# Eight-core attention and expert layer: panel 0 made during the query projection, weight conversion spread out, a third row buffer, and half of the key tiles turned on TensorE

## What was changed

The order is made anew. Own tiles 0 to 7 and the eight key tiles of panel 0 are made first, alternating, in five staging buffers, and are turned by TensorE with an eviction by VectorE; eight of the 32 projection groups run among them, eight behind them, and the other 16 between the first eight jobs. Of the later panels' key tiles every second one is turned on TensorE, the others by DMA; own tiles 8 to 15 stay with the DMA. A third buffer for a panel's rows lies in the half of `Q` that is no longer needed. The matrix of the projection comes in four loads and takes the place of the output matrix, which is loaded after the projection. Conversions begin at job 2 and follow a rate for each panel, 80 in attention and 16 behind it; the 12 of the shared expert are gone: its f32 weights go straight into their buffers at the start of the second stage, and from there to DRAM. There the normalised rows have six buffers instead of three, and they are stored without the load of the shared weights ahead of them in the queue. The combination begins two items earlier. The new order function places `tp` (transposes) and `te` (their eviction) one job behind each unit.

```diff
-NCONV = NEX2 * WCOL // CVW
-NCONV_ATT = 92
+NCONV = NEXP * WCOL // CVW
+NCONV_ATT = 80
+UNITS = [("own", k) for k in range(4)]
+for _k in range(4):
+    UNITS += [("own", 4 + _k), ("key", 2 * _k), ("key", 2 * _k + 1)]
+NFRONT = len(UNITS)
+UNITS += [("own", _k) for _k in range(8, NSLOT)] + [("key", _k) for _k in range(PKT, NPANEL * PKT)]
+UIX = {use: n for n, use in enumerate(UNITS)}
+MADE = {1: (4, 11), 2: (17, 28), 3: (31, 40), 4: (44, 50), 5: (51, 56), 6: (57, 62), 7: (62, 67)}
+UNIT_JOB = [-1] * (NFRONT + 4) + [0, 1, 2, 3]
+UNIT_JOB += [MADE[p][0] + (MADE[p][1] - MADE[p][0]) * kt // (PKT - 1) for p in range(1, NPANEL) for kt in range(PKT)]
+CONV_RATE = {0: 1.2, 1: 1.5, 2: 1.5, 3: 1.25, 4: 1.0, 5: 0.75, 6: 0.5, 7: 0.0}
+ON_PE = [n < NFRONT or (UNITS[n][0] == "key" and UNITS[n][1] % 2 == 1) for n in range(NUNIT)]
+TURNS = [n for n in range(NUNIT) if ON_PE[n]]
+TURN_DMA = [n for n in range(NUNIT) if not ON_PE[n]]
...
+def load_order():
+    events = [((UNIT_JOB[n - 3] + 0.6 if n >= NFRONT + 3 else -2, 0, n), "load") for n in range(NUNIT)]
+    for n in TURN_DMA:
+        kind, k = UNITS[n]
+        free = FIRST[k // PKT - 1] if kind == "key" and k >= 2 * PKT else 0
+        events.append(((max(UNIT_JOB[n] + 0.5, free), 1, n), "turn"))
+    return [(what, at[2]) for at, what in sorted(events)]
...
+STGB = [n % 5 if n < NFRONT else n % 3 for n in range(NUNIT)]
+STGN = [STGB[:n + 1].count(STGB[n]) for n in range(NUNIT)]
+STGP = [max([q for q in range(n) if STGB[q] == STGB[n]], default=-1) for n in range(NUNIT)]
+QENG = ["A" if g < 16 or g % 2 == 0 else "V" for g in range(NQ)]
+QA = [QENG[:g].count("A") for g in range(NQ + 1)]
+QV = [QENG[:g].count("V") for g in range(NQ + 1)]
+VBUF = [0, 1, 0, 1, 2, 0, 1, 2]
...
+        def rows_free(w, k):
+            p = k // PKT
+            if VBUF[p] == 2 and p < 6:
+                w.wait_ge(qk_done, FIRST[3] + 2)
+            elif p >= 2:
+                last = max(q for q in range(p) if VBUF[q] == VBUF[p])
+                w.wait_ge(pv_done, FIRST[last + 1])
...
+            for q in range(4):
+                cols = slice(q * 2048, (q + 1) * 2048)
+                w.wait_ge(u_norm, 2 * q)
+                g.dma_start(QKB[:, cols], qk_img[:, cols]).then_inc(qkb_in[q], 16)
...
+                if (what, k) == ("q", NQ - 1):
+                    w.wait_ge(q_mm, NQ)
+                    g.dma_start(OVB[:, :], ov_img).then_inc(ovb_in, 16)
                 elif what == "qk":
-                    while c < NCONV_ATT and (c - 8) * len(JOBS) < (k + 1) * (NCONV_ATT - 8):
+                    due += CONV_RATE[JOBS[k][0]] if k >= 2 else 0.0
+                    while c < min(NCONV_ATT, int(due)):
                         w.wait_ge(qk_done, k + 1)
                         convert(g, c)
...
-            n, lo = (NEXP + c // 6) % NEX2, (c % 6) * CVW
+            n, lo = c // 6, (c % 6) * CVW
...
+            def tp(n):
+                w.wait_ge(o_tp, TURNS.index(n) + 1)
+                cols_free(w, n)
+                v.tensor_copy(unit_cols(n), b3(turn_out(n)[:, :], 128)).then_inc(o_ev, 1)
...
+            def tp(n):
+                w.wait_ge(u_norm, n + 1)
+                if n < NFRONT:
+                    w.wait_ge(o_ev, n - 1)
+                else:
+                    bank_free(w, ("tp", n))
+                for dch in range(8):
+                    ins = t.transpose(turn_out(n)[:, dch * 128:(dch + 1) * 128],
+                                      unit_row(n)[:, dch * 128:(dch + 1) * 128], IDB[:, :])
+                ins.then_inc(o_tp, 1)
...
-        XRL = WB1[:, 0:3 * D]
+        XRL = WB1[:, 6 * D:12 * D]
...
-            s.wait_ge(cv_done, 16 * 12)
-            for h in range(2):
-                n = NEXP + h
-                s.dma_start(WBS[h][:, 0:8192], wb13[n * 128:(n + 1) * 128, :]).then_inc(sw_in[h], 16)
-                s.dma_start(WBS[h][:, 8192:WCOL], wb2[n * 128:(n + 1) * 128, :]).then_inc(sw_in[h], 16)
             for m in range(NSLOT):
                 s.wait_ge(t_split, 2 * m + 1)
-                s.dma_start(xn_d[m * 128:(m + 1) * 128, :], xrow(m)).then_inc(xn_out[m % 3], 16)
+                s.dma_start(xn_d[m * 128:(m + 1) * 128, :], xrow(m)).then_inc(xn_out[m % 6], 16)
+            for h in range(2):
+                rows_of = slice((NEXP + h) * 128, (NEXP + h + 1) * 128)
+                s.wait_ge(s13_in[h], 16)
+                s.dma_start(wb13[rows_of, :], WBS[h][:, 0:8192]).then_inc(sh_out, 16)
+                s.wait_ge(s2_in[h], 16)
+                s.dma_start(wb2[rows_of, :], WBS[h][:, 8192:WCOL]).then_inc(sh_out, 16)
             for i in range(NTILE):
...
+            for h in range(2):
+                g.dma_start(WBS[h][:, 0:8192], w_img[NEXP + h][:, 0:8192]).then_inc(s13_in[h], 16)
+            for h in range(2):
+                g.dma_start(WBS[h][:, 8192:WCOL], w_img[NEXP + h][:, 8192:WCOL]).then_inc(s2_in[h], 16)
...
+                if i >= 2:
+                    w.wait_ge(sh_out, 64)
...
-                w.wait_ge(xn_out[0], 16 * 6)
-                w.wait_ge(xn_out[1], 16 * 5)
-                w.wait_ge(xn_out[2], 16 * 5)
-                w.wait_ge(t_hi, NSLOT)
...
-                if i >= NTILE + 7:
-                    combine(3 * (i - NTILE - 6))
+                if i >= NTILE + 5:
+                    combine(3 * (i - NTILE - 4))
```

More of the change, by code:

```diff
@@ L62, with finish_at @@
 NQ = 32
-NCONV = NEX2 * WCOL // CVW
-NCONV_ATT = 92
-def attention_order():
-    order = [("unit", u) for u in range(5)]
-    nu = 5
-    for g in range(NQ):
+NCONV = NEXP * WCOL // CVW
[13 more added lines that the diff above has]
+TURN_DMA = [n for n in range(NUNIT) if not ON_PE[n]]
+def finish_at(m):
+    return FIRST[m // 2] + m % 2 if m >= 2 else 14 + m
+def attention_order():
+    order = []
+    late = []
+    for n in range(NFRONT):
+        order.append(("unit", n))
+        if n % 2:
+            order.append(("pair", n - 1))
+            if n >= 3:
+                order += [("tp", n - 3), ("tp", n - 2)]
+        elif n >= 4:
+            order += [("te", n - 4), ("te", n - 3)]
+        order += late
+        late = []
+        if 6 <= n < 14:
+            order.append(("q", n - 6))
+            late.append(("qe", n - 6))
+    n = NFRONT
+    order += [("te", n - 4), ("te", n - 3), ("tp", n - 2), ("tp", n - 1), ("te", n - 2), ("te", n - 1)]
+    nu = NFRONT
+    for g in range(8, 16):
         order.append(("q", g))
-        while nu < 5 + (19 * (g + 1)) // NQ:
+        if g % 2:
             order.append(("unit", nu))
             nu += 1
+        order.append(("qe", g))
     def after(j):
         for m in range(NSLOT):
-            d = j - (FIRST[m // 2] + m % 2)
+            d = j - finish_at(m)
             if d == 3:
@@ L86, in after, with cols_job @@
                 order.append(("fov", m))
[L88 to L104, removed]
+    def cols_job(n):
+        p = UNITS[n][1] // PKT
+        return FIRST[p - 1] if p >= 2 else 0
+    turn = NFRONT
+    for j in range(len(JOBS)):
+        order.append(("qk", j))
+        if 1 <= j < 9:
+            order += [("q", 14 + 2 * j), ("qe", 14 + 2 * j)]
+        if j >= 1:
+            order += [("ll", j - 1), ("pt", j - 1)]
+        if j >= 2:
+            order.append(("pv", j - 2))
+        if 1 <= j < 9:
+            order += [("q", 15 + 2 * j), ("qe", 15 + 2 * j)]
+        while nu < NUNIT and UNIT_JOB[nu] <= j:
+            order.append(("unit", nu))
+            nu += 1
+        while turn < len(TURNS) and UNIT_JOB[TURNS[turn]] < j and cols_job(TURNS[turn]) <= j:
+            order += [("tp", TURNS[turn]), ("te", TURNS[turn])]
+            turn += 1
+        after(j)
     j = len(JOBS)
@@ L111, in attention_order @@
     return order
-ORDER = attention_order()
+def load_order():
[5 more added lines that the diff above has]
+    return [(what, at[2]) for at, what in sorted(events)]
+ORDER = attention_order()
+LOADS = load_order()
+BANK = [use for use in ORDER if use[0] in ("tp", "ftp") or (use[0] == "q" and use[1] >= 16)]
+BANK = [use for use in BANK if use[0] != "tp" or use[1] >= NFRONT]
+STGB = [n % 5 if n < NFRONT else n % 3 for n in range(NUNIT)]
[5 more added lines that the diff above has]
+VBUF = [0, 1, 0, 1, 2, 0, 1, 2]
 SUSERS = [(what, k) for what, k in ORDER if what in ("qk", "fov")]
@@ L183, in smc, with stg @@
             return SM[:, c:c + n]
[L185 to L189, removed]
+        def stg(n):
+            b = STGB[n]
+            return [STG[:, 0:D], STG[:, D:2 * D], STG[:, 2 * D:3 * D], XOWNF[:, :], XLNBF[:, :].bitcast(F32)][b]
         C_NM, C_LL = 0, 16
@@ L205, in build_program @@
         PTS = sb("PTS", [128, 3072], BF16, attn)
-        XLNT, QKB = KP[1], VP[1]
+        QKB = OVB
+        XLNT = ACC[:, 12 * D:16 * D].bitcast(BF16)
+        ROWS = ACC[:, 10 * D:12 * D].bitcast(BF16)
         FB, FT = XLNBF[:, 0:D], XLNBF[:, D:2 * D]
@@ L211, in build_program @@
         PSPT = ps("PSPT", [128, 1024], BF16, pan)
+        alias = contextlib.ExitStack()
+        PSQ = ps("PSQ", [128, 512], F32, alias)
```

(158 more changed lines are left out.)

67 lines of the change are left out of this document (23 added, 44 removed).

## What the kernel has to compute

```python
x = x + attn(_layernorm(x), qk, ov)
x = x + ffn(_layernorm(x), gate_w, w1, w2, w3, ws1, ws2, ws3)

# attn, x of 2 x 8192 x 1024, causal, one head
scores = einsum('bsd,de,bte->bst', x, qk, x) / 32
out = einsum('bst,btd,de->bse', softmax(causal(scores)), x, ov)

# ffn: 16 experts (2 of 4 groups, top 4), intermediate 512, and a shared expert of 1024
c = scatter(weights, indices)                  # from softmax(x @ gate_w.T)
a = silu(einsum('td,edi->tei', x, w1)) * einsum('td,edi->tei', x, w3)
y = einsum('tei,eid,te->td', a, w2, c)
z = silu(x @ ws1) * (x @ ws3) @ ws2
out = y + z
```

## Where the time went without the edit

| What | Value |
|---|---|
| median of 3 executions | 1678.03 us (1674.14 to 1686.22) |
| the profiled execution's own time, its span | 1685.25 us, 1683.8 us (core 4, the slowest; the cores lie between 1649.8 and 1683.8) |
| TensorE, VectorE, ScalarE, GpSimd busy | 80%, 47%, 33%, 23% of the span |
| TensorE busy, 0 to 168 us | 73.7 us, no instruction in the first 42 us |
| TensorE busy, 168 to 756 us | 533.3 us |
| first DMA of the second stage issued | 837.9 us |
| TensorE busy, 840 to 960 us | 59.2 us, none from 860 to 880 us |
| DMA engines busy, each stretch of 168 to 756 us | 0.92 to 1.05 of the time |
| 524 transposes of probabilities, 128x128, 168 to 756 us | 41.4 us of TensorE |
| TensorE waiting for turned own tiles | 73.6 us in 4 waits, longest 48.2 us |
| TensorE waiting for turned key tiles | 62.5 us in 5 waits, longest 28.1 us |
| VectorE copy of 128x1024 f32 from PSUM | 1.23 us |
| last instruction of the expert matmuls, end of the span | 1612.5 us, 1683.8 us |

### Profiler output for the unedited kernel

The page is one execution under the profiler, slowest core; times in us unless marked ns, Lnnn a source line. Parts: engine busy times, 40 slices in busy tenths (PEclk is TensorE's granted clock), DMA queues, the critical chain, the costliest instruction groups (busy, mean ns, idle before and its releaser), DMA issues. The chain is left out here.

```text
span 1683.7 us, 24317 instructions; the slowest of 8 cores (1649.8 to 1683.8 us)
## 1 busy us (share of the span) xinstructions
PE 1345.9 (80%) x7852; PEld 673.0 (40%) x7852; DVE 783.6 (47%) x1386; ACT 561.0 (33%) x942; POOL 380.1 (23%) x450
## 2 busy tenths in 40 slices
PE   0656998999979787657542599999999999999940
PEld 0222444444434333323221454455555555554420
DVE  1433543655636435344431368344443344432696
ACT  1444542544525335243432534111222111222210
POOL 0000000001000000000000101445555545543462
PEclk9988999999989898879765599999999999999975
DMA  9898999999998978898449933976968775878798
GB/s 182 172 179 171 163 143 109 150 158 131 153 137 154 155 101 152 108 165 147 95 114 184 139 57 131 333 225 211 308 207 267 284 211 154 278 227 301 272 320 307
DMA packets 171051, 313.86 MB, mean 186 GB/s; under 512 B 110448, under 2 KB 110960, under 8 KB 165040
## 3 DMA queue, kind: packets, MB, share of 16 engines
q0 software_dynamic: 57936, 188.74, 52.3%
q1 hardware_dynamic: 112992, 123.58, 31.3%
HBM read 490.10 MB, written 110.62 MB: 357 GB/s over the span
## 5 line engine op out<-in xcount | busy, mean ns | idle before, releaser
L563 PE MATMUL PS_PV<-VP,PTS 128*128 128x512 bf16 x1088 | 252.1, 385 | 0.0
L334 POOL DMA_DIRECT2D wb<-w_img x108 | 57.3, 532 | 718.6 <-PE PS_SE L542 304.2
L1056 DVE TENSOR_TENSOR SCR<-SIL,H 128x512 bf16<-128x512 f32 x95 | 65.2, 686 | 276.2 <-PE H L1280 276.2
L1280 PE MATMUL H<-WBS,SCR 128*128 128x512 bf16 x752 | 170.0, 379 | 1.8 <-ACT SCR L1124 1.8
L542 PE MATMUL PS_SO<-KP,Q 128*128 128x512 bf16 x664 | 154.9, 387 | 0.0
L563 PEld LDWEIGHTS PS_PV<-VP,PTS 128*128 128x128 bf16 x1088 | 105.1, 99 | 115.7 <-issue 7.2
L521 PE MATMUL PS_PV<-KP,VP 128*128 128x512 bf16 x256 | 67.5, 431 | 79.0 <-DMA KP<-VP 69.2
L345 DVE BATCH_NORM_STATS2 SM<-STG 128x6 f32<-128x512 f32 x80 | 55.1, 689 | 121.0 <-DMA STG<-x_seq 73.7
L391 DVE SCALAR_TENSOR_TENSOR ACC<-ACC,SM,PS_PV 128x1024 f32<-128x1024 f32 x56 | 71.7, 1280 | 83.2 <-PE PS_PV L563 82.9
L542 PE MATMUL PS_SE<-KP,Q 128*128 128x512 bf16 x424 | 106.7, 407 | 0.0
L1138 ACT ACTIVATE SIL<-H 128x512 f32<-128x512 f32 x95 | 56.8, 598 | 149.2 <-PE H L1280 149.2
(11 more groups left out here) (191 smaller groups left out, 2074.1 us busy)
## 6 DMA issues: line engine op xcount, KB each, us to landing
wb<-w_img POOLq DMA_DIRECT2D x108, 512.0 KB, 12.2
STG<-x_seq SPq DMA_DIRECT2D x64, 512.0 KB, 9.7
ys_d<-APRS SPq DMA_DIRECT2D x40, 512.0 KB, 6.0
ys_d<-XF SPq DMA_DIRECT2D x39, 512.0 KB, 6.1
STG<-x_own SPq DMA_DIRECT2D x16, 512.0 KB, 5.4
XOWNF<-x_own POOLq DMA_DIRECT2D x16, 512.0 KB, 7.6
out<-ACC SPq DMA_DIRECT2D x16, 512.0 KB, 8.1
WBS<-wb SPq DMA_DIRECT2D x2, 2048.0 KB, 20.0
```

Source lines behind the costliest of these rows:

```text
L334: g.dma_start(dst, src).then_inc(cv_done, 16)
L563: ins = t.matmul(PS_PV[:, half * 512:(half + 1) * 512], PTS[:, lo: lo + 128], vslice(p % 2, kt, half * 512, 512), start=(kt == 0), stop=(k ...
L1056: v.tensor_mul(two(AB, i, 512), sil(i), H3[i % 2][:, :]).then_inc(h_mul, 1)
L1280: ins = t.matmul(ps_h[:, :], two(XT, x, 1024)[:, dch * 128:(dch + 1) * 128], WB[b % 4][:, off + dch * 512: off + (dch + 1) * 512], start=( ...
```

## On the chip

Faster: a run takes 3.4% less time than it did.

The change made the kernel faster: a ratio of 0.9656 to the kernel before (95% interval 0.9595 to 0.9717), 1621.5 and 1622.4 us against 1679.5 us. The profiled execution took 1621.54 us, with a span of 1620.0 us on core 7; the other cores lie between 1573.2 and 1611.2 us. The forecast was 1565 us.

The account below looks back on a forecast made before the run. TensorE was taken as full in mid-attention and near its limit in expert matmuls, with holes elsewhere waiting for DMAs. Savings of 88 (attention), 25 (head) and 5 us (combination) gave 1678 - 118 = 1560, taken as 1565 us, range 1525 to 1615.

Parts of the forecast that it names:

- attention ends near 750 us: End of attention: with an earlier first job and 30 us of stalls it ends near 750 instead of 838 us, 88 us saved.
- a first job at about 85 us: Front of attention: the first job starts at about 85 us instead of 168 us, with 28 us of projection done before it.
- 612 + 22 us of TensorE work: Attention after the first job: 612 us of remaining TensorE work plus about 22 us for 28 later tiles turned there.
- 30 us of stalls: Attention after the first job: TensorE stalls allowed for in the forecast end near 750 us, 30 us.
- the sum of 1560 us: Whole kernel: 1678 us less 118 us of savings in attention, head and combination; 1565 us was then taken.
- DMA then has slack in attention: Attention: 44 of 80 transposing DMAs and 12 conversions go, some 45 us and 110 us of DMA time, leaving slack.
- The turns on TensorE: Attention: 28 later tiles turned on TensorE cost 0.7 to 0.9 us each, about 22 us; 16 more fall into the idle front.
- The head, forecast to give 25 us: Head of the second stage: stores wait 42.9 and 16.4 us behind shared weights; six buffers and another queue return perhaps 25 us.
- that other queue: Head of the second stage: stores on a queue apart from the shared weights, with six buffers, give back perhaps 25 us.
- The tail, forecast to give 5 us: End of the second stage: the earlier combination gives some 5 us.
- The strongest way to slower: In-order turns behind one PSUM bank and VectorE's evictions stop matmuls, and f32 weights block the head: about 1700 us; slower 0.03.
- The f32 weights, feared at 50 us: Head of the second stage, part of the way to slower: 12.6 MB of f32 weights block it for 50 us more.

## Looking back

### Why the prediction was right in direction and wrong in size

**The main cause of the measured 3.4%.** It is the second stage with its 12 conversions fewer, not the new attention. With the changed second stage on the old attention the kernel took 1630.3 us, a ratio of 0.9707; with the changed attention on the old second stage the ratio was 0.9897, 1% faster. Put on top of the changed second stage, the new attention took the ratio from 0.9707 to 0.9656, which the intervals do not tell apart. By medians over the cores the second stage alone gives 27.2 us in the attention, whose DMA engines it relieves (last exponent at 774.4 instead of 801.6 us), 29.4 us between the first normalisation and the first shared matmul (56.4 instead of 85.8 us) and 12.8 us in the tail (57.8 instead of 70.6 us). It loses 14.3 us in front of the first normalisation (56.2 instead of 41.9 us).

**The step that failed: attention ends near 750 us.** The prediction added up a first job at about 85 us, 612 + 22 us of TensorE work and 30 us of stalls, for which it gave no row. The first two terms held: the first exponent came at 78 us, and on the slowest core TensorE was busy for 594.8 us between 84 and 770 us and 28.2 us up to 810 us, 623 us in all. The stalls were mis-sized: 810 - 84 - 623 = 103 us instead of 30 us, so attention ended 60 us late, at 810 us. With 8 us less from the head and 8 us more from the tail (below), these 60 us are the difference between the sum of 1560 us and the measured 1622 us, but for 2 us. The busy times of the changed kernel by panel (0, 1, 2, 3, 4, 5 to 7, and the rest of attention; core 7; PE first after the length, then PEld, DVE, ACT, POOL, granted clock, DMA, GB/s) show where:

```profile
84.00:232.00 148.00, 133.26 (x711) 64.14 (x712) 62.45 (x111) 56.55 (x95) 8.84 (x17) 0.95 0.81 126
232.00:370.00 138.00, 120.73 (x682) 59.53 (x681) 69.94 (x127) 56.84 (x99) 12.97 (x25) 0.95 0.94 137
370.00:487.00 117.00, 100.50 (x561) 49.73 (x560) 58.30 (x109) 46.61 (x85) 11.26 (x22) 0.91 0.95 135
487.00:588.00 101.00, 82.73 (x462) 40.60 (x461) 54.59 (x106) 46.91 (x86) 7.38 (x15) 0.90 0.99 144
588.00:667.00 79.00, 71.23 (x404) 34.98 (x402) 50.86 (x100) 43.38 (x80) 5.23 (x10) 0.96 0.84 144
667.00:770.00 103.00, 86.32 (x485) 43.11 (x486) 57.86 (x114) 51.82 (x96) 3.17 (x6) 0.92 0.47 102
770.00:810.00 40.00, 28.16 (x150) 13.16 (x147) 16.79 (x26) 9.07 (x12) 1.79 (x4) 0.91 0.14 40
```

TensorE is idle for 15 to 18 us in each of panels 0 to 3, beside DMA engines at 0.81 to 0.99. In the kernel before (core 4), panels 1 and 2 had no such hole, panel 0 had 9 us and panel 3 had 14 us:

```profile
165.00:291.00 126.00, 117.28 (x627) 57.22 (x638) 58.64 (x106) 52.40 (x84) 10.88 (x22) 0.96 1.01 138
291.00:399.00 108.00, 107.37 (x582) 52.76 (x593) 60.59 (x112) 50.72 (x92) 9.49 (x19) 1.00 0.96 147
399.00:492.00 93.00, 92.47 (x503) 45.45 (x512) 54.80 (x103) 46.27 (x85) 8.50 (x17) 1.00 0.96 159
492.00:586.00 94.00, 79.51 (x422) 38.56 (x430) 48.55 (x92) 41.69 (x76) 6.90 (x14) 0.93 0.96 146
```

The stalls did not go, they moved. From the first to the last exponent on ScalarE, that is from the first job to the last, TensorE is idle for 84.7 us in the kernel before and for 83.3 us in the changed one (medians over the cores). In panels 0 to 3 it went from 26.2 to 64.1 us, in panels 4 to 7 from 58.7 to 21.4 us.

**What the early start turned into.** It gives 81 us ahead of the first job, and panels 0 to 3 take 79 us longer than before (500.2 instead of 421.2 us, sums of medians). Of this, 31.4 us are the 16 projection groups that now run between the first jobs (busy time of their 128 matmuls on the slowest core; moved, not lost), and 38 us are more idle time of TensorE. The remaining 10 us are about the size of the 16 turns that TensorE now makes there (an estimate, from 0.61 us for one in the timeline below). Of the idle time, 19 us are waits at the starts of panels: in the steps, from the last exponent of a panel to the first of the next, into panels 2, 3 and 4 TensorE is idle for 33.8 us instead of 15.1 us, where the old order, relieved of 12 conversions, has 5.7 us. Another 13 us are in panel 0, which had none in the median before. One of these steps, into panel 2 on core 7, as the timeline shows it (start us, us, engine and line, in brackets the idle time before):

```profile
335.13 2.33 SPq L408 DMA_TRANSPOSE KP<-VP  x1
...
351.24 0.61 PE L666 MATMUL PSTP<-IDB,VP 128*128 128x128 bf16 x8
...
352.71 0.68 DVE L474 COPY KP<-PSTP 128x1024 bf16<-128x1024 bf16 x1
367.88 0.10 PEld L696 LDWEIGHTS PS_SE<-MASKBB,IDB 128*128 128x128 bf16 x1 [16.21 <-issue]
367.92 0.59 PE L696 MATMUL PS_SE<-MASKBB,IDB 128*128 128x512 bf16 x1 [16.06 <-DMA KP<-VP]
```

The panel's last turn by DMA is issued at 335.1 us and lands at 367.7 us. The tile turned on TensorE after it was ready at 353.4 us, so TensorE waits 16 us for the DMA, and the granted clock falls with it, as the busy times of three stretches show: 0.50 (1.2 GHz, the lower level) in the idle ten microseconds, 0.66 in the mean of the next ten, then 1.00 (2.4 GHz).

```profile
356.00:366.00 10.00, 0.00 (x0) 0.00 (x0) 0.00 (x0) 0.00 (x0) 0.00 (x0) 0.50 1.15 132
366.00:376.00 10.00, 8.09 (x33) 3.78 (x34) 1.23 (x4) 1.88 (x4) 1.02 (x2) 0.66 0.50 132
376.00:386.00 10.00, 10.00 (x51) 4.67 (x50) 5.33 (x8) 1.89 (x4) 0.52 (x1) 1.00 0.70 101
```

What makes these transfers late is the rate of the conversions. At an even 1.15 a job instead of up to 1.5, turns and loads landed in 8.3 us instead of 15.2 and 16.3 us between 230 and 480 us, the DMA engines were at 0.81 instead of 0.95 there, and the steps into panels 2 and 3 were 7.6 us on every core. That kernel took 1611.1 us (ratio 0.9592), which the intervals do not tell from the changed one; its last exponent came 13 to 21 us earlier (two kernels with the changed attention had it at 756.3 and 763.9 us), but on the slowest core 12 of 15 us were lost again before the first shared matmul. What held the step into panel 4 at 17.9 us there stays open.

**"DMA then has slack in attention" was half right.** The turns and the 12 conversions did free DMA time, but the conversions begin later and run at up to 1.5 a job in panels 1 to 3, so the engines stayed at 0.94 to 0.99 there and fell to 0.47 in panels 5 to 7. Where the DMA did get slack, it paid without an early start: 12 conversions fewer alone took the old attention 27 us forward and TensorE's idle time in it from 84.7 to 59.8 us.

**The turns on TensorE** were priced high rather than low, at 22 us for 28 (eight transposes took 0.61 us in the timeline, 17 us for 28), and they pay: given back to the DMA, the kernel took 1662.6 us (ratio 0.9907). Turning the other half as well gave 1625.9 us (0.9682), no further gain: 20 us came back as panel 4 grew from 74.2 to 94.0 us.

**The head, forecast to give 25 us, gave 16.6 us net.** 29.3 us were won up to the first shared matmul and 12.7 us lost in front of the first normalisation, where the load of the small tables took 19.1 us beside 12.6 MB of shared weights. Putting the tables first moved the wait and did not remove it: 13.7 us less before the first normalisation, 12.1 us more behind it. The stores come late beside the same weights. The 16 conversions left for this stage run beside them in both kernels (50.5 us to landing, 18.0 us before), and no run tells their part from that of the weights. The Trainium skill says, in "DMA: Bandwidth & Descriptors", section "Issuing engines are not separate DMA queues", that DMAs started by different engines run on the same 16 DMA engines and interleave. The trace agrees: on another queue than the shared weights a store of 256 KB still took 32.7 us to land (median of 16), against 13.4 us before, when the stores stood behind the weights in one queue. The forecast counted on that other queue.

**The tail, forecast to give 5 us, gave 12.9 us.** The combination that starts two items earlier is the one change that acts there: behind the last matmul of an expert's first layer 57.7 instead of 70.6 us were left, 57.8 us with the second stage alone, and 70.1 us with the new attention and the late combination. It was not run by itself.

**The strongest way to slower** named turns that stand in order behind one bank. That wait is real (with all key tiles on TensorE, 41 us in its three largest groups between 230 and 640 us), but with half of the tiles it is 22.5 us there, less than the 41 us that the turns save. The f32 weights, feared at 50 us, cost 12.7 us in front of the first normalisation.

### What to carry to other kernels

An early start is worth what the next limit leaves of it: before counting it, ask which resource the stretch behind it runs on. Here 81 us ahead of the first job met DMA engines at 0.81 to 0.99, and 79 us of it went into the next four panels, part as moved work and part as waits. Taking transfers out of a stretch that is near the DMA limit can be worth more than reordering it (27 us for 12 conversions), and a background stream is best not fastest where the foreground needs the queue most (an even rate halved the landing times, though the whole kernel gained 0.6% at most); one change alone, on the chip, tells which half of a joint change pays.

### Not expected of the hardware

A share near 0.95 of the DMA engines says little of how long one transfer takes. Between 230 and 480 us turns by DMA landed in 8.9 us (median) in the kernel before, at a share of 0.96 (core 4), and in 15.2 us in the changed one, at 0.95 (core 7); the last one of a panel took 32.5 us. Nor does a small relief act in proportion: with 36 instead of 40 conversions of 512 KB in this stretch the share was 0.81, and turns landed in 8.3 us.

Packets of 256 bytes, which are those of the turns, took 2.2 us of the 16 engines' time for a turn of 256 KB in the kernel before (mean of 80), where the stretch from 168 to 756 us holds 50 loads of 512 KB at about 2 us each (102 us of large packets on the same queue); so a turn cost as much DMA time as a load of twice its bytes.
